# Scan bodies of 32 states, 19 products on the vector engine, three of eight input blocks by a diagonal, half of y copied by the scalar engine

## The chip, the cores and the metric

The kernel runs on one core of a Trainium2 chip. Its engines are PE (matmuls, and the weight loads PEld that go with them), DVE (vector), ACT (scalar), POOL (GpSimd) and SP, which here only issues transfers. A time is that of one execution on the device in microseconds, and a kernel's figure is the median of several executions.

## The reference, cut to what matters

The model is one decoder layer: a Mamba mixer, cross attention and a mixture of experts. The change lies in the mixer, and nearly all of it in its scan:

```
u      = silu(conv(xi) + conv_b)                # 2 x 1024 tokens x 512 channels
delta  = softplus(dt_r @ W_dt + b_dt)
A      = -exp(A_log)                            # 512 channels x 64 states
for t in tokens:
    dA = exp(delta[t] * A)
    h  = h * dA + (delta[t] * u[t]) * B[t]      # h: channels x 64 states
    y[t] = sum over states of h * C[t]
y = (y + u * D) * silu(z);  out = y @ W_out
```

The inputs are drawn at random: x has 2 sequences of 1024 tokens with 256 features, B and C have 64 values a token.

## The kernel before, in words

The first stage (`stage_mixer_in`) computes u, delta, the gates silu(z), and duT, which is delta * u with the tokens on the partitions. It stores the gates, C and a table `diag_dram` in DRAM. For each state and each of the last `DIAG` = 2 of the 8 blocks of 128 tokens, the table holds B of those tokens on the diagonal of a 128x128 block; ACT's queue clears the table from a zeroed part of duT (`clear`, L468), then SP scatters the values of B into it, for the first sequence with one transfer for 4 states and one block (L360), for the second with one transfer a state during the second quarter (`next_diagonal`, L788).

The scan (`stage_scan`) goes over 4 quarters (2 sequences x 2 halves of the channels), in each over 64 states, and for each state over 2 blocks of 128 channels: 512 tiles of 128 channels x 1024 tokens. For a tile the engines do this:

- ACT scales the first 6 blocks of duT by B of the state (`inT`, L856, once for both tiles of a state) and forms `decay` = exp(delta * A) (L862).
- PE brings the 6 blocks into the layout channels x tokens by a transpose each (L882), and forms the last 2 by a matmul of duT with the diagonal `B_diag` (L887). Both fill one of two PSUM banks `inp`. In the trace a float32 matmul is two records, a transpose is one.
- DVE runs the recurrence over the 1024 tokens (L973) into one of four buffers `state` (the trace names them x).
- POOL multiplies it by C (L1052) into `prod`. A tile whose number in the body is in `DVE_PRODS` is multiplied by DVE instead (L981), after the scan of the next tile.
- PE adds the product into `yT` in PSUM (`add_up`, L896). In tiles 12 to 27 of a quarter it also adds a sixteenth of u * D each (`add_skip`, L905).

PE writes the inputs of tile i + 3 ahead of the sum of tile i. SP loads the rows of C and the diagonal of a state into one of 4 buffers each (L809, L802). A body is `BODY` = 16 states, 32 tiles, with one product on DVE, tile 17. Of a quarter's 4 bodies PE, DVE and SP have the first and the last written out and run the middle two in a loop; ACT and POOL loop over all four.

At the opening of the next quarter DVE copies y of the last one out of yT in two halves behind tile 2 (`take`, L988), PE waits for both before it sums tile 0, turns y back (`back`, L910), and DVE multiplies it by the gates ahead of tiles 8 and 10 (`gated`, L996). After the last quarter the same happens once more, between matmuls with W_out (`project`, L942). The order of the work on each engine is the order in which the code is written; only semaphores hold an engine back.

Of the kernel before, what the change touches and what calls it, by code (L numbers as in the profile page):

```python
# [22 lines left out]
P = 128  # L23
# [14 lines left out]
QM = 2  # L38
QD = MB // QM
QUARTERS = NB * QD  # L40
DIAG = 2
# [642 lines left out]
def stage_scan(nc, io, mem):  # L684
# [8 lines left out]
    BODY = 16  # L693
# [10 lines left out]
    DVE_PRODS = (17,)  # L704
    POOL_TURN, DVE_TURN = TILES - len(DVE_PRODS), len(DVE_PRODS)
# [4 lines left out]
    with ExitStack() as ctx:  # L710
# [8 lines left out]
        inT = [sb(f"inT{i}", [P, BB, QM * P]) for i in range(N_T)]  # L719
# [47 lines left out]
        def product(eng, at, i):  # L767

            back, j = divmod(i, TILES)
            pool_before = sum(1 for t in range(j + 1) if t not in DVE_PRODS)  # L770
            dve_before = j + 1 - pool_before
            if j in DVE_PRODS:
                eng.wait_ge(prod_dve, (at.turns + back) * DVE_TURN + dve_before + DVE_PROD_FREE)
            else:
                eng.wait_ge(prod_done, (at.turns + back) * POOL_TURN + pool_before + PROD_FREE)
# [9 lines left out]
        def _(sp):  # L785
# [5 lines left out]
            def loads(at, opening=False, last=False):  # L791

                quarter, b, turn = at.quarter, at.b, at.turn
                for n in range(BODY):
                    freed = QM * ((n - N_C) % BODY) + QM - 1
                    if freed in DVE_PRODS:
                        product(sp, at, QM * (n - N_C) + QM - 1)
                    else:
                        sp.wait_ge(in_full, at.tiles + QM * (n - N_C) + QM + IN_FREE)
# [7 lines left out]
                    product(sp, at, QM * (n - N_C) + (QM - 1 if freed not in DVE_PRODS else 0))  # L807
                    row = mem["C_dram"][b, bass.ds(turn * BODY + n, 1), :]
                    sp.dma_start(C_all[n % N_C][:], row.broadcast_to([P, L])).then_inc(row_in[n % N_C], 16)  # L809
                    if n % SUB == SUB // 2 and not (last and quarter == QUARTERS - 1 and n > SUB):  # L810
# [5 lines left out]
            for quarter in range(QUARTERS):  # L816
# [4 lines left out]
                with nc.sync.Fori(1, TURNS - 1) as turn:  # L821
                    loads(Turn(quarter, turn))
# [22 lines left out]
        def _(act):  # L845
            warm(nc, mem, ACT.Exp, warmed)
            for quarter in range(QUARTERS):
                with nc.scalar.Fori(0, TURNS) as turn:
                    at = Turn(quarter, turn)
                    for n in range(BODY):  # L850
                        s, col = divmod(n, SUB)
                        if col == 0:
                            act.wait_ge(cols_in, at.subs * COL_LOADS + (s + 1) * COL_LOADS)
                        act.wait_ge(in_full, at.tiles + QM * (n - N_T) + QM + IN_FREE)
                        for c in range(ACT_CH):
                            last = nc.scalar.activation(inT[n % N_T][:, c, :], chunks(quarter)[:, c, :], ACT.Identity,  # L856
                                                        scale=B_now[s][:, c, col:col + 1])
                        last.then_inc(inT_act, 1)
                        for k in range(QM):
                            i = QM * n + k  # L860
                            act.wait_ge(scan_done, at.tiles + i - N_DECAY + 1 + SCAN_FREE)
                            nc.scalar.activation(decay[i % N_DECAY][:], mem["delta"][:, at.b, at.half * QM + k, :], ACT.Exp,  # L862
                                                 scale=rates_now[s][:, k, col:col + 1]).then_inc(decay_done, 1)

        @block.tensor
        def _(pe):
# [80 lines left out]
            for quarter in range(QUARTERS):  # L947
                turn_of(Turn(quarter, 0), first=True)
                with nc.tensor.Fori(1, TURNS - 1) as turn:
                    turn_of(Turn(quarter, turn))  # L950
# [14 lines left out]
        def _(dve):  # L965
# [17 lines left out]
            def take(quarter):  # L983

                dve.wait_ge(summed, (quarter + 1) * NS * QM + SUM_FREE)
                for j in range(Y_HALVES):
                    cs = slice(j * BB // Y_HALVES, (j + 1) * BB // Y_HALVES)
                    nc.vector.tensor_copy(chunks(quarter)[:, cs, :], yT[:, cs, :]).then_inc(yT_taken, 1)  # L988
# [9 lines left out]
            def steps(at, first=False, last=False):  # L998

                for i in range(TILES):  # L1000
# [3 lines left out]
                    if i - 1 in DVE_PRODS:  # L1004
# [916 lines left out]
```

## Time and profile before

| | us |
|---|---|
| median of 3 runs | 1718.34 (1718.11 to 1722.38) |
| the profiled execution's own time | 1720.45 |
| its span, first to last instruction | 1718.6 |
| POOL busy, products of the scan | 1174.4 in 496 |
| DVE busy, scans | 1140.1 in 512 |
| PE busy over the span | 1591.8 (93%) |
| ACT busy over the span | 1374.0 (80%) |

A line of the timeline merges instructions of one form that follow one another on an engine: start, time from the first's start to the last's end, engine, line, operation, tiles, count, and in brackets how long the engine had been idle before and what ended that. The duration of one instruction overlaps the next one's start a little, so paces are read from starts: the time of a row less one duration, over the count less one. C_all, B_diag and the like stand without their buffer numbers.

### The profile page before, as it was taken

Reading aid. Unit: us, or ns where it says so; the run is one execution under the profiler, and the core shown is the slowest. Engines: PE = TensorE matmul, PEld = TensorE weight load, DVE = VectorE, ACT = ScalarE, POOL = GpSimd, SP = SyncE. Lnnn points to the kernel's source line nnn. Section 1 sums busy time; section 2 is a strip of 40 time slices with the busy share of each in tenths; the row PEclk is TensorE's granted clock in tenths of the full one; section 3 lists DMA queues with packets and bytes.
Section 4 is the critical chain, followed back from the end, with each engine's and each line's share of the span. In section 5 each row is a group of like instructions: output and inputs, shape, how many; then the busy total and the mean of one; then the engine's idle time right before and its main releaser. Section 6 shows DMA issues by size and latency. Waiting matters only on the chain. (4 is left out here: it accounts for less than half of the span.)

```text
span 1718.6 us, 33800 instructions
## 1 busy us (share of the span) xinstructions
PE 1591.8 (93%) x11508; PEld 1372.7 (80%) x11508; DVE 1492.9 (87%) x1237; ACT 1374.0 (80%) x2396; POOL 1292.9 (75%) x593
## 2 busy tenths in 40 slices
PE   7977999999899999989999998999999989999896
PEld 3635988888898888889888888988888867777684
DVE  7798999999999999999999999999999555555466
ACT  5887999999899999989999998999999043332242
POOL 0025999999999999999999999999999112222533
PEclk9988999999999999999999999999999999998999
DMA  5814444444544545554445454444444464000573
GB/s 166 136 55 148 139 146 148 137 151 143 180 137 142 144 144 145 149 165 138 146 139 150 143 159 144 142 147 145 145 145 146 147 184 170 0 1 17 180 208 123
DMA packets 197183, 236.14 MB, mean 137 GB/s; under 512 B 81764, under 2 KB 159296, under 8 KB 196817
## 3 DMA queue, kind: packets, MB, share of 16 engines
q1 hardware_dynamic: 185793, 217.86, 41.5%
q0 software_dynamic: 3072, 8.39, 1.6%
q10 hardware_dynamic: 8208, 8.39, 1.5%
q8 instruction: 73, 1.20, 0.3%
q14 instruction: 37, 0.30, 0.1%
HBM read 199.46 MB, written 34.11 MB: 136 GB/s over the span
## 5 line engine op out<-in xcount | busy, mean ns | idle before, releaser
L1052 POOL TENSOR_TENSOR prod<-x,C_all 128x1024 f32<-128x1024 f32 x496 | 1174.4, 2418 | 24.8 <-DVE x L973 23.7
L973 DVE TENSOR_TENSOR_SCAN x<-decay,inp 128x1024 f32<-128x1024 f32 x512 | 1140.1, 2273 | 19.2 <-PE inp L887 8.9
L856 ACT ACTIVATE inT<-duT,B_now 128x256 f32<-128x256 f32 x1536 | 640.0, 496 | 21.4 <-PE inp L887 13.9
L896 PE MATMUL yT<-ident,prod 128*128 128x128 f32 x4096 | 549.7, 277 | 48.0 <-DVE duT L988 6.9
L862 ACT ACTIVATE decay<-delta,rates_now 128x1024 f32<-128x1024 f32 x512 | 557.5, 1137 | 2.6 <-DVE x L973 2.6
L896 PEld LDWEIGHTS yT<-ident,prod 128*128 128x128 f32 x4096 | 448.6, 141 | 106.8 <-POOL prod L1052 96.7
L882 PE MATMUL inp<-ident,inT 128*128 128x128 f32 x3072 | 427.6, 276 | 19.3 <-ACT inT L856 11.1
L882 PEld LDWEIGHTS inp<-ident,inT 128*128 128x128 f32 x3072 | 346.3, 141 | 45.8 <-DVE x L973 24.5
L887 PE MATMUL inp<-B_diag,duT 128*128 128x128 f32 x2048 | 313.1, 275 | 0.4 <-DMA C_all<-C_dram 0.4
L887 PEld LDWEIGHTS inp<-B_diag,duT 128*128 128x128 f32 x2048 | 269.6, 192 | 0.8 <-DMA C_all<-C_dram 0.8
L1250 POOL TENSOR_TENSOR p<-p,den 128x1232 f32<-128x1232 f32 x16 | 36.0, 2251 | 117.2 <-DVE den L1203 117.2
L681 POOL TENSOR_TENSOR xn<-delta,u 128x1024 f32<-128x1024 f32 x8 | 18.8, 2353 | 121.9 <-DVE delta L628 121.9
L1290 PE MATMUL o_ps<-vo_in,pT 128*128 128x256 f32 (+1 forms) x320 | 71.7, 379 | 0.0
L1448 POOL DMA_INDIRECT delta<-eo_dram,slot x32 | 31.1, 972 | 53.9 <-DMA eo_dram<-eo 44.8
L1266 PE MATMUL s_ps<-G,xT 128*128 128x385 f32 (+1 forms) x192 | 70.2, 515 | 0.9 <-ACT xT L1135 0.9
L1148 ACT ACTIVATE pT<-pT_ps 128x512 f32<-128x512 f32 (+1 forms) x48 | 21.9, 489 | 57.5 <-PE pT_ps L1278 56.8
L1290 PEld LDWEIGHTS o_ps<-vo_in,pT 128*128 128x128 f32 (+1 forms) x320 | 59.6, 190 | 7.4
L419 PE MATMUL mm<-xnT,w_in 128*128 128x512 f32 x128 | 62.4, 643 | 2.2 <-ACT xnT L452 1.7
L1266 PEld LDWEIGHTS s_ps<-G,xT 128*128 128x128 f32 x192 | 35.6, 192 | 27.7 <-issue 13.3
L419 PEld LDWEIGHTS mm<-xnT,w_in 128*128 128x128 f32 x128 | 25.8, 208 | 33.0 <-issue 29.9
L1197 DVE SCALAR_TENSOR_TENSOR p<-s_ps,upper 128x385 f32<-128x385 f32 (+1 forms) x48 | 27.8, 584 | 27.9 <-PE s_ps L1266 27.7
L1441 POOL DMA_INDIRECT xs_dram<-x,slot x32 | 31.5, 983 | 24.7 <-DVE slot L1561 15.2
(189 smaller groups left out, 1121.6 us busy)
## 6 DMA issues: line engine op xcount, KB each, us to landing
C_all<-C_dram SPq DMA_DIRECT2D x256, 512.0 KB, 3.8
B_diag<-diag_dram SPq DMA_DIRECT2D x256, 128.0 KB, 3.6
diag_dram<-duT ACTq DMA_DIRECT2D x1, 8192.0 KB, 26.4
xs_dram<-zero SPq DMA_DIRECT2D x2, 2944.0 KB, 17.6
eo_dram<-eo SPq DMA_DIRECT2D x46, 128.0 KB, 2.3
xs<-xs_dram SPq DMA_DIRECT2D x22, 256.0 KB, 3.6
sz_dram<-sz SPq DMA_DIRECT2D x8, 512.0 KB, 2.9
sz_q<-sz_dram SPq DMA_DIRECT2D x4, 1024.0 KB, 7.6
```

Of the source, the lines that this page charges most:

```text
L419: last = nc.tensor.matmul(o[:, cols], w_in[:, k, j * P:(j + 1) * P], xnT[b][:, k, cols], start=(k == 0), stop=(k == KD - 1))
L856: last = nc.scalar.activation(inT[n % N_T][:, c, :], chunks(quarter)[:, c, :], ACT.Identity, scale=B_now[s][:, c, col:col + 1])
L862: nc.scalar.activation(decay[i % N_DECAY][:], mem["delta"][:, at.b, at.half * QM + k, :], ACT.Exp, scale=rates_now[s][:, k, col:col + 1]). ...
L882: nc.tensor.transpose(bank(at, i)[:, c * P:(c + 1) * P], inT[n % N_T][:, c, k * P:(k + 1) * P], mem["ident"][:])
L887: last = nc.tensor.matmul(bank(at, i)[:, c * P:(c + 1) * P], chunks(quarter)[:, c, k * P:(k + 1) * P], B_diag[n % N_C][:, c - ACT_CH, :], ...
L896: last = nc.tensor.matmul(yT[:, c, k * P:(k + 1) * P], prod[i % N_PROD][:, c * P:(c + 1) * P], mem["ident"][:], start=start and c % 2 == 0 ...
L973: nc.vector.tensor_tensor_scan(state[i % N_STATE][:], decay[i % N_DECAY][:], bank(at, i)[:], 0.0, ALU.mult, ALU.add).then_inc(scan_done, 1)
L1052: nc.gpsimd.tensor_tensor(prod[i % N_PROD][:], state[i % N_STATE][:], C_all[n % N_C][:], ALU.mult).then_inc(prod_done, 1)
L1250: nc.gpsimd.tensor_tensor(p[s][:], p[s][:], den[s][:].unsqueeze(2).broadcast_to([P, H, S2]), ALU.mult).then_inc(p_done, 1)
L1266: last = nc.tensor.matmul(s_ps[g][:, 0:(h1 - h0) * S2], xT[s % 2][:, k, :], mem["G"][:, batch(s), k, h0 * S2:h1 * S2], start=(k == 0), sto ...
L1290: last = nc.tensor.matmul(o_ps[s % 2][:], pT[0:w, c, :], vo[0:w, batch(s), c, :], start=(c == 0), stop=(c == HJ_CHUNKS - 1))
L1441: nc.gpsimd.indirect_dma_start(mem[f"xs_dram{b}"], bass.IndirectOffsetOnAxis(ap=slot[b][:, k, i:i + 1], axis=0), x[:, b * BB + i, :], None ...
```

## The change

- `DIAG` goes from 2 to 3: PE forms three of the eight blocks by a diagonal matmul and transposes five, ACT scales five. The table in DRAM has three blocks a state, and the zeroed part of duT is 384 columns wide.
- `BODY` goes from 16 to 32 states. A quarter has 2 bodies of 64 tiles. PE, DVE, SP and POOL have them all written out; ACT keeps a loop of one round for the second body.
- `DVE_PRODS` is a list for each of the 8 bodies: tiles 13, 33 and 53, but in the first body of quarters 1 to 3 tile 49 alone, and in the last body tile 63 too.
- Of y, DVE copies the first half and ACT the second (`take_half`), on ACT behind the decays of the third state of the next quarter.

```
-DIAG = 2
+DIAG = 3
...
-    BODY = 16
+    BODY = 32
...
-    DVE_PRODS = (17,)
-    POOL_TURN, DVE_TURN = TILES - len(DVE_PRODS), len(DVE_PRODS)
+    DVE_PRODS = [(49,), (13, 33, 53)] * QUARTERS
+    DVE_PRODS[0] = (13, 33, 53)
+    DVE_PRODS[-1] = (13, 33, 53, TILES - 1)
...
+            def take_half(quarter):
+
+                cs = slice(BB // Y_HALVES, BB)
+                act.wait_ge(summed, (quarter + 1) * NS * QM + SUM_FREE)
+                nc.scalar.activation(chunks(quarter)[:, cs, :], yT[:, cs, :], ACT.Copy).then_inc(yT_taken, 1)
...
+                    if first and at.quarter and n == 2:
+                        take_half(at.quarter - 1)
...
             for quarter in range(QUARTERS):
                 turn_of(Turn(quarter, 0), first=True)
-                with nc.tensor.Fori(1, TURNS - 1) as turn:
-                    turn_of(Turn(quarter, turn))
                 turn_of(Turn(quarter, TURNS - 1), last=True)
...
-                for j in range(Y_HALVES):
-                    cs = slice(j * BB // Y_HALVES, (j + 1) * BB // Y_HALVES)
-                    nc.vector.tensor_copy(chunks(quarter)[:, cs, :], yT[:, cs, :]).then_inc(yT_taken, 1)
+                cs = slice(0, BB // Y_HALVES)
+                nc.vector.tensor_copy(chunks(quarter)[:, cs, :], yT[:, cs, :]).then_inc(yT_taken, 1)
...
-                    if i - 1 in DVE_PRODS:
+                    if i and on_dve(at, i - 1):
                         multiply(at, i - 1)
                     if first and at.quarter and i == 2:
                         take(at.quarter - 1)
+                if on_dve(at, TILES - 1):
+                    multiply(at, TILES - 1)
...
-                with nc.gpsimd.Fori(0, TURNS) as turn:
+                for turn in range(TURNS):
```

On DVE, around the opening of quarter 1, the program before has this order (x<-decay,inp is a scan, duT<-yT the copy of y, u<-inp,sz_q a gate):

```order
L973 SCALAR_TENSOR_TENSOR x<-decay,inp 128x1024 x16
L988 COPY duT<-yT 128x4x256 x2
L973 SCALAR_TENSOR_TENSOR x<-decay,inp 128x1024 x5
L996 TENSOR_TENSOR u<-inp,sz_q 128x1024
L973 SCALAR_TENSOR_TENSOR x<-decay,inp 128x1024 x2
L996 TENSOR_TENSOR u<-inp,sz_q 128x1024
L973 SCALAR_TENSOR_TENSOR x<-decay,inp 128x1024 x9
L981 TENSOR_TENSOR prod<-x,C_all 128x1024
L973 SCALAR_TENSOR_TENSOR x<-decay,inp 128x1024 x13
```

and now, with the lines of the changed kernel, this:

```order
L997 TENSOR_TENSOR prod<-x,C_all 128x1024
L989 SCALAR_TENSOR_TENSOR x<-decay,inp 128x1024 x12
L1003 COPY duT<-yT 128x4x256
L989 SCALAR_TENSOR_TENSOR x<-decay,inp 128x1024 x5
L1011 TENSOR_TENSOR u<-inp,sz_q 128x1024
L989 SCALAR_TENSOR_TENSOR x<-decay,inp 128x1024 x2
L1011 TENSOR_TENSOR u<-inp,sz_q 128x1024
L989 SCALAR_TENSOR_TENSOR x<-decay,inp 128x1024 x41
L997 TENSOR_TENSOR prod<-x,C_all 128x1024
L989 SCALAR_TENSOR_TENSOR x<-decay,inp 128x1024 x28
```

One of the two copies is gone from DVE, the products on DVE stand 24 scans apart across a body's end and 48 in the opening body, and the gates have kept their places.

On PE, in the first body, a tile before the first skip product and one with it had these rows (inp<-ident,inT transposes, inp<-B_diag,duT diagonal matmuls, yT<-ident,prod sums, yT<-skip_diag,u the skip product):

```order
L882 MATMUL inp<-ident,inT 128x128 x6
L887 MATMUL inp<-B_diag,duT 128x128 x2
L896 MATMUL yT<-ident,prod 128x128 x8
L905 MATMUL yT<-skip_diag,u 128x128
L882 MATMUL inp<-ident,inT 128x128 x6
L887 MATMUL inp<-B_diag,duT 128x128 x2
```

and now have these:

```order
L900 MATMUL inp<-ident,inT 128x128 x5
L905 MATMUL inp<-B_diag,duT 128x128 x3
L914 MATMUL yT<-ident,prod 128x128 x8
L923 MATMUL yT<-skip_diag,u 128x128
L900 MATMUL inp<-ident,inT 128x128 x5
L905 MATMUL inp<-B_diag,duT 128x128 x3
```

In every tile one transpose has become a diagonal matmul; the sums and the skip products stand where they stood.

On ACT, at the opening of quarter 1, the copy of y now stands behind the decays of the third state:

```order
L866 ACTIVATE inT<-duT,B_now 128x256 x5
L872 ACTIVATE decay<-delta,rates_now 128x1024 x2
L856 ACTIVATE duT<-yT 128x4x256
L866 ACTIVATE inT<-duT,B_now 128x256 x5
L872 ACTIVATE decay<-delta,rates_now 128x1024 x2
```

Before, each inT had six activations there, and ACT had no copy of y.

## Rows read from the trace of the kernel before

**Rows 1.** Timeline of DVE, five stretches: start, us, engine, line, operation, count [idle].
```profile
151.63 35.08 DVE L973 TENSOR_TENSOR_SCAN x<-decay,inp 128x1024 f32<-128x1024 f32 x16 [4.72 <-PE inp L887]
186.98 6.96 DVE L973 TENSOR_TENSOR_SCAN x<-decay,inp 128x1024 f32<-128x1024 f32 x3 [0.27 <-PE inp L887]
...
415.44 35.01 DVE L973 TENSOR_TENSOR_SCAN x<-decay,inp 128x1024 f32<-128x1024 f32 x16
...
492.46 1.20 DVE L981 TENSOR_TENSOR prod<-x,C_all 128x1024 f32<-128x1024 f32 x1
...
748.92 2.33 DVE L988 COPY duT<-yT 128x1024 f32<-128x1024 f32 x2
...
763.84 4.47 DVE L973 TENSOR_TENSOR_SCAN x<-decay,inp 128x1024 f32<-128x1024 f32 x2 [0.36 <-PE inp L887]
...
1307.84 28.41 DVE L973 TENSOR_TENSOR_SCAN x<-decay,inp 128x1024 f32<-128x1024 f32 x13
```

**Rows 2.** Busy us (x instructions) per engine, PE clock, DMA share, GB/s.
```profile
500.00:600.00 100.00, 96.18 (x807) 89.02 (x805) 98.98 (x47) 99.15 (x176) 99.88 (x44) 1.00 0.50 145
```

**Rows 3.** Timeline of POOL, start of the scan.
```profile
154.10 39.73 POOL L1052 TENSOR_TENSOR prod<-x,C_all 128x1024 f32<-128x1024 f32 x17 [12.87 <-DVE x L973]
```

**Rows 4.** Timeline of ACT and of PE's weight loads, full lead.
```profile
400.40 2.51 ACT L856 ACTIVATE inT<-duT,B_now 128x256 f32<-128x256 f32 x6
...
402.81 2.17 ACT L862 ACTIVATE decay<-delta,rates_now 128x1024 f32<-128x1024 f32 x2
402.83 0.86 PEld L896 LDWEIGHTS yT<-ident,prod 128*128 128x128 f32 x8 [0.32 <-POOL prod L1052]
```

**Rows 5.** Timeline of POOL, opening of quarter 1.
```profile
458.96 9.38 POOL L1052 TENSOR_TENSOR prod<-x,C_all 128x1024 f32<-128x1024 f32 x4 [1.45 <-DVE x L973]
469.26 4.71 POOL L1052 TENSOR_TENSOR prod<-x,C_all 128x1024 f32<-128x1024 f32 x2 [0.91 <-DVE x L973]
475.20 16.44 POOL L1052 TENSOR_TENSOR prod<-x,C_all 128x1024 f32<-128x1024 f32 x7 [1.23 <-DVE x L973]
492.62 8.03 POOL L1052 TENSOR_TENSOR prod<-x,C_all 128x1024 f32<-128x1024 f32 x3 [0.98 <-DVE x L973]
```

**Rows 6.** Timeline of POOL, opening of quarter 2.
```profile
766.21 4.72 POOL L1052 TENSOR_TENSOR prod<-x,C_all 128x1024 f32<-128x1024 f32 x2 [0.79 <-DVE x L973]
772.15 16.42 POOL L1052 TENSOR_TENSOR prod<-x,C_all 128x1024 f32<-128x1024 f32 x7 [1.23 <-DVE x L973]
```

**Rows 7.** All instructions of POOL's line 1052.
```profile
L1052 POOL TENSOR_TENSOR prod<-x,C_all x496: 2341/2384/3342, 154.1 to 1338.2; 128x1024 f32<-128x1024 f32 x166
```

**Rows 8.** Timeline of PE's weight loads, a tile with a skip product.
```profile
486.10 0.69 PEld L882 LDWEIGHTS inp<-ident,inT 128*128 128x128 f32 x6
...
486.75 0.53 PEld L887 LDWEIGHTS inp<-B_diag,duT 128*128 128x128 f32 x4
...
487.20 0.91 PEld L896 LDWEIGHTS yT<-ident,prod 128*128 128x128 f32 x8
...
488.07 0.30 PEld L905 LDWEIGHTS yT<-skip_diag,u 128*128 128x128 f32 x2
```

**Rows 9.** First stage: the clearing's landing (last number), timelines of SP and ACT.
```profile
diag_dram<-duT ACTq DMA_DIRECT2D x1, 8192.0 KB, 26.4
...
62.24 22.94 SPq L360 DMA_DIRECT2D diag_dram<-B  x32
...
98.84 38.03 SPq L350 DMA_DIRECT2D sz_dram<-sz  x7
...
122.88 1.94 ACT L474 ACTIVATE sz<-mm 128x1024 f32<-128x1024 f32 x2
```

**Rows 10.** The page's group of diagonal weight loads: busy, mean ns, idle before.
```profile
L887 PEld LDWEIGHTS inp<-B_diag,duT 128*128 128x128 f32 x2048 | 269.6, 192 | 0.8 <-DMA C_all<-C_dram 0.8
```

**Rows 11.** Timeline behind the last scan.
```profile
1336.86 3.62 PE L942 MATMUL inp<-w_out,u 128*128 128x256 f32 x16
...
1342.26 2.36 DVE L988 COPY duT<-yT 128x1024 f32<-128x1024 f32 x2 [6.02 <-PE yT L896]
```

## What the change does to the time: the prediction

> **What bounds the kernel now.** I read the page's head first, then the busy share of a stretch inside the scan, then the costliest groups, and then the order of time of POOL, DVE and PE one by one. The reader is to see three things. First, the scans run from 151.63 to 1307.84 + 28.41 = 1336.25 [rows 1], 1185 us of the whole, and in it four engines are over 96% busy at once [rows 2], so shares of busy time don't tell the bound. Second, the paces do. POOL starts one product per (39.73 - 2.39) / 16 = 2.334 us [rows 3], the same behind a loop's end as within a body. DVE, when nothing holds it, starts one scan per (35.01 - 2.26) / 15 = 2.18 us [rows 1]. So in the stretches without extras DVE gains 0.155 us a tile on POOL. I call "lead" the time from the end of a scan to the start of its product on POOL. At the start of quarter 0 it grows from 0.2 us by 0.155 a tile for 14 tiles and stops near 2.4, when DVE's first wait on PE appears (0.27 at 186.98) [rows 1]: with a full lead DVE, ACT (2.41 us for six blocks and 2.17 for two decays of a state, nearly without a gap) and PE all march at POOL's pace, and PE waits 0.32 us a tile for the product [rows 4]. Third, POOL is kept from that pace only by DVE. A product formed on DVE stretches the one on POOL beside it: three products from 492.62 take 8.03 us where they would take 2 x 2.334 + 2.38 = 7.05, so 0.98, call it 1.0 [rows 5]. And POOL waits for scans where DVE does other work at the opening of quarters 1 to 3: 1.45 + 0.91 + 1.23 + 0.98 = 4.57 us in quarter 1 [rows 5], 0.79 + 1.23 and again about 1 in quarter 2 [rows 6], quarter 3 alike. That is 10.6 us in three openings.
>
> The ledger of POOL from its first product at 154.10 to its last at 1338.2 [rows 3, 7] is then 495 starts x 2.334 = 1155.3, 16 stretches of 1.0 = 16, openings 10.6, together 1181.9 of 1184.1; the 2.2 left are small waits (0.1 to 0.3) ahead of DVE's products.
>
> **The change part by part.** *Shares of products.* DVE forms 3+3, 1+3, 1+3, 1+4 = 19 instead of 16, POOL 493 instead of 496. POOL's own time falls by 3 x 2.334 = 7.0 and three stretches come back, 3.0: net 4.0. On DVE each costs 1.20 [rows 1]. Per body of 64 tiles, DVE needs 64 x 2.18 = 139.5 plus 3.6 for three products = 143.1, POOL 61 x 2.334 + 3 = 145.4. So POOL stays the bound of a whole body with 2.3 us to spare. Within a body a product on DVE uses the lead up: it skips a tile for POOL (2.33) and takes 1.20 of DVE while POOL is stretched by 1.0, so it ends the lead at 0.1, and if the lead was L before, POOL waits about 2.2 - L. From there it takes 14 to 15 tiles to fill. The products stand 20 tiles apart, enough, save where PE slows the refilling (below).
>
> *Openings.* One half of y goes to ACT, so DVE's copying falls from 2.33 us [rows 1] to 1.2; each gate keeps its 1.20 plus the 0.36 in which DVE waits for PE to fill the bank again [rows 1], and PE needs 0.11 more for that: 1.67. There is no DVE product until tile 49. From the product at tile 53 of the body before, the lead at tile 2 is 0.1 + 11 x 0.155 = 1.8; less the copy 0.8 at tile 3; 1.3 at tile 7; the first gate takes it to 0.1 and POOL waits 0.3; the second, two tiles on, makes it wait 1.67 + 0.1 - 0.23 - 0.155 = 1.4. That is 1.7 an opening, 5.1 for three, instead of 10.6: 5.5 saved. ACT's half costs 1.1 by its nearest row (half of 2.17, an activation over as many elements [rows 4]); ends 1.0 and 2.3. It gives up one block of 2.41 / 6 = 0.40 us in each of 256 states, 103 us in all, so ACT has 0.4 us of air in each 4.67, and its half is hidden unless it doubles; then PE's first sum of the quarter is 1.2 late, at most 3.6 in all.
>
> *PE.* A tile has 6 transposes, 2 matmuls of two passes, 8 sums: 18 loads from 486.10 to 488.07 = 0.1095 each [rows 8], a pass as dear as a transpose. Now it has 5, 3 and 8: 19 loads, 2.08 us. It hides in the 0.32 of [rows 4] and lowers the full lead by 0.11, so every DVE product met at full lead costs POOL some 0.1 more: 16 x 0.1 = 1.6. In the 16 tiles of each quarter with a skip product it is 21 loads = 2.30 us against POOL's 2.334: no loss, but the refilling drops from 0.155 to 0.03 a tile. In quarter 0 this hits the product at 33: lead 0.1 + 13 x 0.03 + 5 x 0.155 = 1.3, a wait of 0.9. Ends for a load pair: 0 (all in the wait) and 0.16 a tile if a pass costs 0.53 / 4 = 0.13.
>
> *Transfers.* A diagonal is 192 KB instead of 128 beside C's 512, 10% more at a DMA share of 0.50 [rows 2]; behind the first rows PE never waits for one [rows 10], so nothing; ends 0 and +3. In the first stage the clearing takes 26.4 x 1.5 = 39.6 us [rows 9], 13.2 later; then SP issues 48 scatters instead of 32 at 22.94 / 32 = 0.72 [rows 9], 11.5 more. SP, past its scatters at 85.2, is past them by 110 at the latest, where the next store of a gate is due at 98.84 [rows 9]. That store is late by 11 us and frees a buffer ACT asks for in its gates from 122.9 on [rows 9]: hidden, with some 9 us left, and one for one beyond. The first scan waits for the first rows (0.8 in all [rows 10]), now behind a larger diagonal, and for one more matmul at PE's low clock: +0.7; ends 0 and 1.5.
>
> *Loops.* POOL, PE, DVE and SP lose theirs. POOL's 39.73 for 17 and all bodies behind show no gap at a body's end, so I take 0; ends -2 and +2. By the Trainium skill (Runtime: NRT & Kernel Launch, Instruction fetch mechanics) a taken branch out of the fetched window stalls the engine until its code is there; by that rule the change would give something at each of POOL's 12 jumps, but the trace shows none of it on POOL.
>
> *The end.* What follows the last scan is PE's: project starts 0.6 after it and takes 3.62, then two sums, and the copy of y begins at 1342.26 [rows 11], but PE is back in project until 1345.7, later than both halves of the copy. So the halved copy gains nothing here, and the last product on DVE neither; what counts is the end of the last scan.
>
> **Sum.** POOL from first to last product: 492 x 2.334 = 1148.3, 18 stretches 18.0, openings 5.1, small waits 3.0 (1.6, quarter 0's 0.9 and 0.5 for the rest) = 1174.4. The last product on POOL is now tile 510, with a lead of 0.1 + 7 x 0.155 = 1.2; the last scan ends 2.18 - 1.2 = 1.0 after its start: 154.1 + 0.7 + 1174.4 + 1.0 = 1330.2, against 1336.25: -6.1. The profiled execution had 1720.45 us (1.85 beside the span); it becomes 1714.4. The median of the runs shown is 1718.34, 2.1 under the profiled one; less 6.1 that is 1712.2, and I forecast 1712.
>
> A rule that speaks against the change: two products at once. The row shows 0.98 of stretch for a DVE product of 1.20 that began 0.16 before POOL's [rows 5, 1]. The Trainium skill (SBUF — State Buffer, Who interferes with whom) has DVE with two SBUF inputs and GpSimd share a port under an exclusive lock, whoever issues first keeping it for the whole instruction. By that POOL would lose 1.04, which is 1 us more in the sum; and a gate, with one input in PSUM, nothing; the trace agrees in this, with 4.71 for two products beside a gate [rows 5].
>
> **The rivals.**
> *The lock turned round, 0.07.* If DVE's product is issued while one of POOL runs, DVE waits for it. In the trace it didn't (1.20, the one at 492.46 [rows 1]). With products at other leads it could: half of POOL's on average, 1.2. A body of three then costs DVE 139.5 + 3 x 2.4 = 146.7, 1.3 over POOL's, five bodies 6.5: 1718. Against it: a shorter full lead makes DVE's product come later, when POOL's is over.
> *The openings stay as dear, 0.17.* The gates, not the copy, cause 2.0 of the 3.0 in quarter 2 [rows 6]. If a copy by ACT comes late, or PE's first sum does, only part of 5.5 comes: 2 to 3 less, 1715.
> *POOL never late, 0.10.* If the openings and the first body cost nothing, 5 to 6 more: 1706.5. For it speaks that DVE alone needs 512 x 2.18 + 19 x 1.20 + 3 x (1.2 + 2 x 1.67) = 1153 us of the 1179 from first to last scan; against it that two gates stand two tiles apart.
> *PE sets the pace in the skip stretches (slower), 0.13.* 64 tiles with 21 loads. 2.30 holds only if PE never waits. If it waits in each for a scan or product, as its 0.32 elsewhere [rows 4], a tile is 2.58 to 2.62 instead of 2.334, 64 x 0.26 = 17, less 6: 1729; half of it, 1720. It decides from 0.03 + 6.1 / 64 = 0.13 us of waiting a tile. Against it: 18 to 20 loads run without a gap in [rows 8].
> *Transfers or code late, 0.05:* +3 to +5 over the forecast, 1716.
> *As worked out, 0.48:* 1712, its own range 1709 to 1716.
>
> **How the numbers follow.** 0.3% of 1718.34 is 5.2 us, about what a measurement of this kernel tells from no change; faster means under 1713.2. The forecast lies 1 us under that, so of its 0.48 I give 0.35 to faster and 0.13 to no change; POOL never late adds 0.10 to faster; dear openings 0.04 to faster and 0.13 to no change, the lock 0.07 to no change, transfers 0.04 to it and 0.01 to slower, PE 0.03 to it and 0.10 to slower. Faster 0.49, same 0.40, slower 0.11. The range runs from 1706 (never late) to 1722 (half of PE's case).
>
> **What would show it.** POOL: 493 products, pace 2.334, waits of 0.3 and 1.4 at each opening and none of 1.45. Nineteen DVE products of 1.20. PE: 19 loads in 2.08 us, 2.30 with skip, the wait for products down from 0.32 to 0.2. ACT with waits of 0.4 a state. First scan at 152.3, last one over at 1330. The forecast is wrong if POOL's pace isn't 2.334 throughout, if the DVE products exceed 1.3 us, if gaps of POOL in tiles 12 to 27 of a quarter sum to over 1 us, or if ACT's gates near 123 wait.

## The result, and the profile after

The changed kernel takes 1714.62 us (median of 20 runs, 1712.32 to 1720.13) against 1719.62 of the kernel before in the same sessions (20 runs, 1716.46 to 1727.21). The ratio is 0.9971 with a 95% interval of 0.9961 to 0.998: 5.0 us or 0.29% faster. The profiled execution had 1712.72 us and a span of 1710.9, against 1720.45 and 1718.6.

One busy row of the changed kernel, with columns as in [rows 2], and the costliest groups of its page (busy us, mean ns, idle time before and what ended most of it):

```profile
500.00:600.00 100.00, 99.31 (x846) 93.47 (x846) 99.08 (x46) 91.82 (x154) 99.78 (x44) 1.00 0.56 158
```

```profile
L1067 POOL TENSOR_TENSOR prod<-x,C_all 128x1024 f32<-128x1024 f32 x493 | 1165.3, 2426 | 24.5 <-DVE x L989 13.8
...
L866 ACT ACTIVATE inT<-duT,B_now 128x256 f32<-128x256 f32 x1280 | 540.6, 498 | 94.1 <-PE inp L905 93.6
...
L914 PEld LDWEIGHTS yT<-ident,prod 128*128 128x128 f32 x4096 | 451.8, 141 | 54.7 <-POOL prod L1067 47.1
```

POOL is as full as before, PE has gone from 96.2 to 99.3% of the stretch, its wait for products from 96.7 us in all to 47.1, and ACT now waits 94 us: the work taken from ACT went into air on ACT and out of the air on PE, and the bound is where it was.

The place that the forecast rested on is the opening of a quarter. POOL's timeline of the changed kernel at the opening of quarter 1, to be read beside [rows 5]:

```profile
449.60 16.36 POOL L1067 TENSOR_TENSOR prod<-x,C_all 128x1024 f32<-128x1024 f32 x7
466.58 4.70 POOL L1067 TENSOR_TENSOR prod<-x,C_all 128x1024 f32<-128x1024 f32 x2 [0.62 <-issue]
472.63 39.67 POOL L1067 TENSOR_TENSOR prod<-x,C_all 128x1024 f32<-128x1024 f32 x17 [1.36 <-issue]
```

Two waits of 0.62 and 1.36 where there were four of 1.45, 0.91, 1.23 and 0.98. (Where the code is written out, the profile often puts POOL's waits for a scan down to "issue"; they end 0.13 us after the end of the scan that the product needs.) DVE's side of it:

```profile
450.14 1.20 DVE L1003 COPY duT<-yT 128x1024 f32<-128x1024 f32 x1
451.26 2.28 DVE L989 TENSOR_TENSOR_SCAN x<-decay,inp 128x1024 f32<-128x1024 f32 x1
453.75 8.82 DVE L989 TENSOR_TENSOR_SCAN x<-decay,inp 128x1024 f32<-128x1024 f32 x4 [0.21 <-PE inp L905]
462.48 1.20 DVE L1011 TENSOR_TENSOR u<-inp,sz_q 128x1024 f32<-128x1024 f32 x1
464.16 4.46 DVE L989 TENSOR_TENSOR_SCAN x<-decay,inp 128x1024 f32<-128x1024 f32 x2 [0.48 <-PE inp L905]
```

One copy instead of two, the gates where they were, and behind each gate 0.48 of waiting for PE instead of the 0.36 of [rows 1], the 0.11 of the third diagonal.

The time from POOL's first to its last product can be split up in any of the traces, one trace a kernel: the number of starts times the pace (the mean of the intervals between starts that neither a stretch nor a wait lengthens, some 450 in each), the intervals lengthened behind a product on DVE (stretch), the waits in tiles 0 to 11 of quarters 1 to 3 (openings) and the other waits, nearly all ahead of a product on DVE. The sums below are made so, in us.

| kernel | products on DVE | first scan | last scan over | first to last product | pace | starts x pace | stretch | openings | other waits | from last scan to the end |
|---|---|---|---|---|---|---|---|---|---|---|
| before | 16 | 151.6 | 1336.2 | 1184.1 | 2.3343 | 1155.5 | 15.9 | 8.0 | 4.6 | 382.4 |
| changed | 19 | 153.1 | 1330.1 | 1173.6 | 2.3275 | 1145.1 | 16.8 | 6.3 | 5.4 | 380.7 |
| unrolled | 16 | 148.7 | 1331.3 | 1182.0 | 2.3331 | 1154.9 | 15.6 | 6.5 | 5.0 | 379.4 |
| diag3 | 16 | 151.7 | 1336.1 | 1183.8 | 2.3269 | 1151.8 | 15.8 | 9.6 | 6.5 | 381.0 |
| shares | 19 | 151.0 | 1336.0 | 1181.5 | 2.3332 | 1147.9 | 17.6 | 13.8 | 2.1 | 379.5 |
| half_y | 16 | 149.2 | 1328.4 | 1178.6 | 2.3334 | 1155.0 | 15.9 | 2.9 | 4.8 | 385.3 |
| no_dve_products | 0 | 153.1 | 1347.9 | 1194.3 | 2.3263 | 1188.7 | 0 | 5.5 | 0 | 383.9 |
| product_first | 19 | 153.0 | 1375.4 | 1218.6 | 2.3269 | 1144.8 | 0 | 6.2 | 67.5 | 382.8 |
| product_psum | 19 | 153.8 | 1334.5 | 1177.4 | 2.3267 | 1144.8 | 0 | 5.7 | 27.0 | 383.9 |
| dense | 26 | 152.3 | 1320.7 | 1164.9 | 2.3275 | 1128.9 | 23.3 | 6.2 | 6.6 | 383.5 |
| dense_diag2 | 26 | 151.7 | 1319.5 | 1164.3 | 2.3336 | 1131.8 | 24.5 | 4.9 | 3.1 | 384.8 |
| act_six | 19 | 153.0 | 1330.1 | 1173.7 | 2.3276 | 1145.2 | 16.8 | 6.2 | 5.6 | 384.2 |

Two columns vary from trace to trace: the first scan (148.7 to 151.7 in kernels with two diagonals), since SP's first transfer of the stage starts anywhere between 142.2 and 145.5, and what follows the last scan (379.4 to 385.3, though its code is the same but for the last copy of y and the last product). So a single execution says nothing to better than 3 us of the whole. The distance from first to last product is steadier (1173.6 and 1173.7 in changed and act_six), and it is by this distance that the parts are compared. It has one part that comes and goes, 1.5 us in the trace of the kernel before, as unrolled shows below; and the profiled execution of unrolled, at 1712.43 us, was the fastest of its ten, whose median is 1721.79.

### The profile page after: what moved, and what is told of

It reads as the page before. It is cut to its first block and busy times, and to the rows that moved or that the text cites. A ratio compares the mean times of both kernels' runs of the same rounds, so it can differ in the third digit from the quotient of the medians.

```text
span 1710.9 us, 31420 instructions
## 1 busy us (share of the span) xinstructions
PE 1627.3 (95%) x12020; PEld 1427.9 (83%) x12020; DVE 1491.2 (87%) x1236; ACT 1293.7 (76%) x2144; POOL 1283.4 (75%) x590
## 5 line engine op out<-in xcount | busy, mean ns | idle before, releaser
L1067 POOL TENSOR_TENSOR prod<-x,C_all 128x1024 f32<-128x1024 f32 x493 | 1165.3, 2426 | 24.5 <-DVE x L989 13.8
L989 DVE TENSOR_TENSOR_SCAN x<-decay,inp 128x1024 f32<-128x1024 f32 x512 | 1138.6, 2272 | 15.8 <-PE inp L905 9.2
L866 ACT ACTIVATE inT<-duT,B_now 128x256 f32<-128x256 f32 x1280 | 540.6, 498 | 94.1 <-PE inp L905 93.6
L914 PEld LDWEIGHTS yT<-ident,prod 128*128 128x128 f32 x4096 | 451.8, 141 | 54.7 <-POOL prod L1067 47.1
L905 PE MATMUL inp<-B_diag,duT 128*128 128x128 f32 x3072 | 428.1, 276 | 1.6 <-DMA C_all<-C_dram 1.6
L905 PEld LDWEIGHTS inp<-B_diag,duT 128*128 128x128 f32 x3072 | 384.6, 192 | 2.0 <-DMA C_all<-C_dram 2.0
L900 PE MATMUL inp<-ident,inT 128*128 128x128 f32 x2560 | 370.1, 275 | 14.0 <-DVE x L989 8.8
L900 PEld LDWEIGHTS inp<-ident,inT 128*128 128x128 f32 x2560 | 287.8, 141 | 35.9 <-issue 12.2
L1793 PE MATMUL ebank<-w_gu,xsT 128*128 x184 | 48.6, 387 | 0.3 <-ACT xsT L1487 0.3
```

What stands on the lines that cost most here:

```text
L866: last = nc.scalar.activation(inT[n % N_T][:, c, :], chunks(at.quarter)[:, c, :], ACT.Identity, scale=B_now[s % 2][:, c, col:col + 1])
L900: nc.tensor.transpose(bank(at, i)[:, c * P:(c + 1) * P], inT[n % N_T][:, c, k * P:(k + 1) * P], mem["ident"][:])
L905: last = nc.tensor.matmul(bank(at, i)[:, c * P:(c + 1) * P], chunks(quarter)[:, c, k * P:(k + 1) * P], B_diag[n % N_C][:, c - ACT_CH, :], ...
L914: last = nc.tensor.matmul(yT[:, c, k * P:(k + 1) * P], prod[i % N_PROD][:, c * P:(c + 1) * P], mem["ident"][:], start=start and c % 2 == 0 ...
L989: nc.vector.tensor_tensor_scan(state[i % N_STATE][:], decay[i % N_DECAY][:], bank(at, i)[:], 0.0, ALU.mult, ALU.add).then_inc(scan_done, 1)
L1067: nc.gpsimd.tensor_tensor(prod[i % N_PROD][:], state[i % N_STATE][:], C_all[n % N_C][:], ALU.mult).then_inc(prod_done, 1)
```

## The experiments

**unrolled: loops alone.**

```
-DIAG = 3
+DIAG = 2
-    DVE_PRODS = [(49,), (13, 33, 53)] * QUARTERS      (and its two exceptions)
+    DVE_PRODS = [(17, 49)] * (2 * QUARTERS)
...          both halves of y copied by DVE, as before
```

> The kernel before with its bodies of 32 states written out on PE, DVE, SP and POOL, one product on DVE at tiles 17 and 49 of a body of 64, so on the same tiles as before, two diagonal blocks, y copied by DVE alone. Theory (loops cost POOL nothing): the ledger of the kernel before, first product at 154.1, last scan over at 1336.2 +- 0.5, openings 10.6 us of waits. Rival (each loop's jump costs fetching time, hidden in the sum so far): the last scan is over 2 us or more earlier, and the small waits ahead of DVE's products fall.

Measured: ratio to the kernel before 1.0004 (0.9985 to 1.0022). From first to last product 1182.0 against 1184.1. Of the 2.1, 1.5 is one wait, the 1.45 of [rows 5] at tile 4 of quarter 1, which this trace doesn't have. What makes it is PE's clock. Here are the busy rows (columns as in [rows 2]) behind the copy of y at the opening of quarter 1, in the kernel before and in unrolled, and PE's weight loads there, in the same order (sum of tile 0, inputs of tile 4):

```profile
453.00:456.00 3.00, 3.00 (x15) 3.00 (x15) 1.90 (x1) 2.12 (x3) 3.00 (x2) 0.50 0.56 182
450.00:453.00 3.00, 3.00 (x28) 3.00 (x29) 2.91 (x2) 2.13 (x3) 3.00 (x3) 1.00 0.63 177
```

```profile
452.75 1.57 PEld L896 LDWEIGHTS yT<-ident,prod 128*128 128x128 f32 x8 [2.48 <-DVE duT L988]
454.31 1.30 PEld L882 LDWEIGHTS inp<-ident,inT 128*128 128x128 f32 x6
455.59 0.78 PEld L887 LDWEIGHTS inp<-B_diag,duT 128*128 128x128 f32 x4
...
449.91 0.86 PEld L909 LDWEIGHTS yT<-ident,prod 128*128 128x128 f32 x8 [2.49 <-DVE duT L999]
450.73 0.69 PEld L895 LDWEIGHTS inp<-ident,inT 128*128 128x128 f32 x6
451.39 0.53 PEld L900 LDWEIGHTS inp<-B_diag,duT 128*128 128x128 f32 x4
```

In the kernel before the granted clock fell to 0.50, the lower of its two levels, a load took 0.21 us instead of 0.11, and the inputs of tile 4 came 1.6 us later behind the copy. PE had stood idle for the copy for 2.3 us at each opening of before, diag3 and unrolled alike; the clock fell in one of three openings of before, in one of three of diag3 and in none of unrolled. Nine openings are too few to say whether the loops have a part in that.

The small waits haven't fallen (5.0 against 4.6), and the ratio has 1 well inside. So written-out bodies gave POOL nothing that can be told. The last scan was over 5 us earlier than the number I gave, because the first scan was 2.9 us earlier and that wait was missing; that is by the letter the rival's first sign, but neither part of it lies at a jump on POOL.

**diag3: the third diagonal alone.**

```
-DIAG = 2
+DIAG = 3                    # in the kernel before
```

> The kernel before with three diagonal blocks and nothing else. Theory: it costs. First scan 1.4 us later (as in the changed kernel, 153.1 against 151.6); full lead 0.1 shorter, so 16 products on DVE met with 0.1 more of waiting (1.6); 0.11 more at each of six gates (0.7); refilling slower with the skip products of quarter 0, whose product 17 comes late (0.5 to 1): last scan over at 1340 to 1341. Rival (POOL's shorter pace of the changed kernel, 2.328 against 2.334 us, comes from ACT or PE doing less or other work beside it): pace 2.328 here too, 3.4 us less, last scan over at 1337.

Measured: 1.0014 (0.9998 to 1.003). From first to last product 1183.8, 0.3 less than before. Waits rose as the theory says (openings and others 12.6 to 16.1) and POOL's pace fell as the rival says (2.3343 to 2.3269, 3.7 in 495 starts). Of the 3.5 more in waits, 0.3 is the wait at tile 4 of quarter 1, again at the low clock. The two cancel: both were right and neither sum was. The first scan began at 151.7, not 1.4 late.

**shares: bodies of 32 and the new shares alone.**

```
-DIAG = 3
+DIAG = 2                    # in the changed kernel
...          both halves of y copied by DVE, as before
```

> The changed kernel with two diagonal blocks and y copied by DVE alone: bodies of 32 states and the new shares of products. Theory (shares carry the gain): POOL 492 x 2.334 = 1148.3, 18 stretches of 0.95 = 17, openings 3 x 2.6 = 8 (copy 2.3, gates 1.56, no product at 17), small waits 1: 1174 from 154.1, last scan over at 1329. Rival (the diagonal was needed, since ACT at 2.24 us a tile can't follow DVE at 2.18 while it refills its lead, with products every 20 tiles): ACT without a gap, refilling at 0.09 a tile instead of 0.155, POOL waits 0.5 to 1 at every product on DVE and the last scan is over at 1337 or later.

Measured: 0.9978 (0.9964 to 0.9992). From first to last product 1181.5: 0.5 less than unrolled, and 7.5 more than the theory's 1174. The small waits are down to 2.1, so the refilling was fast enough and the rival (ACT) is out; the loss is in the openings, 13.8 us. POOL and DVE at the opening of quarter 1:

```profile
428.29 23.34 POOL L1065 TENSOR_TENSOR prod<-x,C_all 128x1024 f32<-128x1024 f32 x10
452.02 2.36 POOL L1065 TENSOR_TENSOR prod<-x,C_all 128x1024 f32<-128x1024 f32 x1 [0.39 <-DVE x L986]
456.36 2.37 POOL L1065 TENSOR_TENSOR prod<-x,C_all 128x1024 f32<-128x1024 f32 x1 [1.99 <-PE yT L911]
459.26 7.05 POOL L1065 TENSOR_TENSOR prod<-x,C_all 128x1024 f32<-128x1024 f32 x3 [0.53 <-DVE x L986]
```

```profile
447.42 2.32 DVE L1001 COPY duT<-yT 128x1024 f32<-128x1024 f32 x2
449.67 2.27 DVE L986 TENSOR_TENSOR_SCAN x<-decay,inp 128x1024 f32<-128x1024 f32 x1
453.94 2.29 DVE L986 TENSOR_TENSOR_SCAN x<-decay,inp 128x1024 f32<-128x1024 f32 x1 [2.00 <-PE inp L902]
```

The product on DVE at tile 53 leaves a lead of 1.8 us when the copy comes. PE may not sum tile 0 before both halves are out, and has stood idle for them for 2.9 us; the inputs of tile 4 stand behind that sum. The clock and PE's loads there:

```profile
450.00:453.00 3.00, 3.00 (x15) 3.00 (x15) 1.94 (x1) 1.92 (x2) 2.61 (x2) 0.50 0.84 224
```

```profile
449.80 1.57 PEld L911 LDWEIGHTS yT<-ident,prod 128*128 128x128 f32 x8 [3.08 <-DVE duT L1001]
451.35 1.30 PEld L897 LDWEIGHTS inp<-ident,inT 128*128 128x128 f32 x6
452.63 0.98 PEld L902 LDWEIGHTS inp<-B_diag,duT 128*128 128x128 f32 x4
```

The sum and the inputs take 3.81 us where unrolled's rows show 2.01 at the full clock, and that 1.8 is nearly all of the 2.00 for which DVE stands idle. In this kernel the clock fell at all three openings, each time behind 2.9 us of idle PE. POOL waited 2.0, 1.7 and 1.4 us at tile 4 and 0.6 at tile 5 of quarter 1, 5.7 in all; without them the openings would be at 8.1, the theory's 8. So DVE's idle time is the low clock's doing, not the order of the work by itself.

The trace doesn't explain the timed gain, though. The ratio is 3.8 us (1.4 to 6.2), but the last scan is over only 0.2 us before that of the kernel before; the rest of the difference between the two profiled executions lies behind the scan. How often the clock falls in the executions that weren't profiled isn't known.

**half_y: half of y on ACT alone.**

```
+                    if first and at.quarter and n == 2:
+                        take_half(at.quarter - 1)       # in the kernel before
...
-                for j in range(Y_HALVES):
-                    cs = slice(j * BB // Y_HALVES, (j + 1) * BB // Y_HALVES)
+                cs = slice(0, BB // Y_HALVES)
```

> The kernel before with half of y copied by ACT and nothing else. Theory: DVE's copy takes 1.2 instead of 2.33, so POOL waits 1.1 less at each opening, and the extra 1.5 of quarter 1, where PE lay idle for the copy, goes: openings 6 instead of 10.6, last scan over at 1332. Rival (ACT has no air with six blocks, 2.41 + 2.17 of 4.67 us a state, and its copy makes it late): DVE waits for decays behind the copy, 1.1 us each, openings as before and the last scan over at 1336.

Measured: 0.9982 (0.9965 to 0.9999). From first to last product 1178.6, 5.5 less than before and 3.4 less than unrolled, which has no wait at tile 4 either. By the traces it is the largest effect of a single part; by the ratios it is no larger than that of shares (0.9978). POOL at the opening of quarter 1:

```profile
438.66 30.38 POOL L1064 TENSOR_TENSOR prod<-x,C_all 128x1024 f32<-128x1024 f32 x13
469.95 16.42 POOL L1064 TENSOR_TENSOR prod<-x,C_all 128x1024 f32<-128x1024 f32 x7 [0.92 <-DVE x L986]
487.37 12.70 POOL L1064 TENSOR_TENSOR prod<-x,C_all 128x1024 f32<-128x1024 f32 x5 [1.00 <-DVE x L986]
```

Of the four waits of [rows 5], those at the copy and at the first gate are gone; with the product at tile 17 behind them 2.0 an opening are left, 6.0 in all, the theory's number. PE stands idle for the copy for only 1.2 us, and the granted clock is 1.00 at all three openings. ACT's copy made nothing late although ACT still scaled six blocks, so the rival is out.

**no_dve_products: all 512 products on POOL.**

```
-    DVE_PRODS = [(49,), (13, 33, 53)] * QUARTERS      (and its two exceptions)
+    DVE_PRODS = [()] * (2 * QUARTERS)
```

> The changed kernel with all 512 products on POOL. Theory (a product on DVE is worth 2.33 less 0.92 of stretch less 0.2 to 0.3 of waiting = 1.2 net): POOL 511 x 2.328 = 1189.6, openings 3 x (2.1 at most, with a fuller lead at their start 1.3) = 4 to 6, no stretch: 1194 to 1196 from first to last product, the last scan over at 1350, about 20 us later than in the changed kernel. Rival (the stretch is not DVE's doing but the records'): all intervals 2.33 and no more than 3 us of difference.

Measured: 1.0089 (1.0058 to 1.012). From first to last product 1194.3, 20.7 more than changed, that is 1.1 us for each of 19 products; the last scan is over 17.8 later, 2 less than I said, since DVE now has its lead at the end. No interval has the 0.93 any more. The theory holds.

**product_first: DVE's product ahead of the next scan.**

```
                 for i in range(TILES):
...
+                    if i and on_dve(at, i - 1):
+                        dve.wait_ge(in_full, at.tiles + i + 1 + IN_FREE)
+                        multiply(at, i - 1)
                     scan(at, i)
-                    if i and on_dve(at, i - 1):
-                        multiply(at, i - 1)
```

> The changed kernel with DVE's product of tile i ahead of the scan of tile i + 1 instead of behind it. Now it comes about when POOL starts the product of tile i - 1, or within it. Theory (a lock, whoever is first holds it, for products with both inputs in SBUF): either DVE's instruction grows from 1.2 to up to 3.5 us, waiting for POOL's product, or POOL's is stretched by about 1.1; where DVE waits, the lead is used up by 2.3 more, POOL waits that long, and the last scan is over 10 to 40 us later. Rival (they share bandwidth, no lock): DVE's stays near 1.2 to 1.3 and POOL's is stretched by about 0.9 wherever they overlap.

Measured: 1.0246 (1.0214 to 1.0277), the last scan over 45 us later. The 19 products on DVE and the 493 on POOL (ns: least, median, most; first and last start):

```profile
L997 DVE TENSOR_TENSOR prod<-x,C_all x19: 2031/3284/3300, 183.9 to 1375.4; 128x1024 f32<-128x1024 f32 x19
```

```profile
L1068 POOL TENSOR_TENSOR prod<-x,C_all x493: 2339/2377/2482, 155.5 to 1374.0; 128x1024 f32<-128x1024 f32 x165
```

The same instruction of DVE now takes 3.28 instead of 1.20 us, and no product of POOL is stretched. Moved by one scan, it meets a product of POOL that has begun before it, and it is DVE that stands still. That is a lock held by whoever comes first, and sharing is out. It also shows the price of the order: 3.5 us of waiting on POOL for each of 18 products on DVE (62.6 of the 67.5), where the changed kernel pays 0.93 + 0.2. The other 4.9 are waits of 0.1 to 0.6 a few tiles behind nine of these products, where the granted clock had fallen, as here:

```profile
341.20:344.60 3.40, 3.00 (x14) 3.04 (x15) 2.81 (x3) 2.09 (x2) 3.02 (x2) 0.50 0.54 190
```

**product_psum: the same with one input in PSUM.**

```
+                nc.vector.tensor_tensor(prod[...], state[...], bank(at, i + 1), ALU.mult)   # instead of C_all; the product is then a wrong one
```

> As product_first, but DVE's 19 products (18 of them) read the bank of the next tile's input in PSUM instead of C in SBUF: that operand is wrong, the work the same in size. Theory (only two inputs in SBUF hold POOL up): DVE's takes 1.2 each, no interval of POOL is stretched; POOL's intervals are 2.33 but for waits for a late scan, of which the product on DVE now costs 2.2 - lead + about 1.2. Rival (any DVE product beside POOL costs it, or the stretch is POOL waiting for the scan behind the product): intervals behind a DVE product still 0.9 longer with POOL's own duration at 3.3.

Measured: 1.0001 (0.9985 to 1.0017), from first to last product 1177.4.

```profile
L997 DVE TENSOR_TENSOR prod<-x,inp x18: 1220/1222/1223, 185.0 to 1311.5; 128x1024 f32<-128x1024 f32 x18
L997 DVE TENSOR_TENSOR prod<-x,C_all x1: 2531/2531/2531, 1334.5 to 1334.5; 128x1024 f32<-128x1024 f32 x1
```

```profile
L1068 POOL TENSOR_TENSOR prod<-x,C_all x493: 2353/2382/2518, 156.2 to 1333.6; 128x1024 f32<-128x1024 f32 x165
```

With one input in PSUM, DVE's product takes 1.22 us at the very place where it took 3.28, and POOL's longest is 2.52. The one product that kept both inputs in SBUF, the last, took 2.53. POOL waits about 1.4 for the later scan instead (its page puts these waits down to PE's sums, but they end 0.13 us after the scan's end). The theory holds: the lock belongs to two inputs in SBUF.

**dense: 26 products on DVE.**

```
-    DVE_PRODS = [(49,), (13, 33, 53)] * QUARTERS
-    DVE_PRODS[0] = (13, 33, 53)
-    DVE_PRODS[-1] = (13, 33, 53, TILES - 1)
+    DVE_PRODS = [(37, 53), (5, 21, 37, 53)] * QUARTERS
+    DVE_PRODS[0] = (9, 37, 53)
+    DVE_PRODS[-1] = (5, 21, 37, 53, TILES - 1)
```

> The changed kernel with 26 products on DVE instead of 19: tiles 5, 21, 37 and 53, in openings 37 and 53, in the first body 9, 37 and 53, in the last body 63 too. Theory (each product more is worth 1.1 to 1.2 us while 15 tiles lie between, less where a skip stretch or an opening lies in between): 7 more are worth 5 to 8, last scan over at 1323 to 1325, median 0.3 to 0.45% under the changed kernel. Rival (the lead isn't full after 16 tiles, nor at an opening 11 tiles behind a product, and DVE becomes the bound): waits at every product rise to 1 us and the openings cost 3 to 4 each; the last scan is over at 1329 or later.

Measured: 1703.96 us against 1718.9 of the kernel before, ratio 0.9911 (0.9886 to 0.9935). The last scan is over at 1320.7, 9.5 us before the changed kernel's. The waits ahead of DVE's products have stayed at 0.2 to 0.3 with 16 tiles between them; only tile 9 of the first body, where the lead was not yet full, cost 1.0. Seven products more brought 8.7 us from first to last product, 1.2 each: a little over the theory's 5 to 8, with the last scan over 2.3 us before its 1323, and in time 0.6% under the changed kernel instead of 0.3 to 0.45. Nothing of the rival shows.

**dense_diag2: the same with two diagonals.**

```
-DIAG = 3
+DIAG = 2                    # in dense
```

> The kernel with 26 products on DVE (dense) and half of y on ACT, but with two diagonal blocks instead of three. Theory (with the traces so far: three diagonals shorten POOL's pace by 0.0065 us, 3.2 in 485 starts, and lengthen the waits at each DVE product by 0.1, 2.6 in 26, and each gate's by 0.1, 0.6): from first to last product within 1.5 us of dense's 1164.9, the first scan 1 us earlier behind the stage's end, no difference that can be timed. Rival (ACT with six blocks needs 2.24 us a tile at the least, while with 26 products the mean tile is down to 2.28, so ACT or the refilling gives out): ACT without waits, waits of 0.5 us and more at DVE's products, 5 us or more longer than dense.

Measured: 0.9898 (0.9877 to 0.992), 1704.82 us against 1721.42; from first to last product 1164.3, 0.6 less than dense. ACT's waits ahead of its scalings shrink to 8.7 us in all, but the small waits at DVE's products are 3.1 in all, not more. The theory holds: at this density the third diagonal is worth nothing either, and ACT with six blocks still keeps up.

**act_six: ACT's load put back.**

```
-                    for c in range(ACT_CH):
+                    for c in range(ACT_CH + 1):          # the sixth block is read by nobody
```

> The changed kernel with ACT scaling six blocks of each state as before, the sixth read by nobody: PE does what it does in the changed kernel, ACT what it did before. Theory (POOL's pace of 2.3275 against 2.3345 us hangs on ACT's load): pace 2.333 to 2.335, first to last product 3.4 us longer than 1173.6. Rival (it hangs on PE, which does 3 matmuls for 2): pace 2.327 to 2.328, the distance 1173 to 1175. In both ACT's waits, 94 us before its scalings, fall to under 20.

Measured: 0.9962 (0.9939 to 0.9984), pace 2.3276, first to last product 1173.7, ACT's waits 11.6 us. ACT's load makes no difference at all; the theory falls.

## Why the prediction was right, and where not

The forecast was 1712 us, from a fall of 6.1; measured is a fall of 5.0 to 1714.6, inside the range of the likeliest case (1709 to 1716). At 0.29% it lies just on the "no change" side of the 0.3% that I had set, which had 0.40 of the chances against 0.49 for faster; the interval of the ratio leaves 1 out.

- *POOL sets the pace, DVE's lead decides its waits.* Right. The kernel with the product behind the scan, the one without products on DVE and the dense one all follow the ledger to 1 to 3 us. The last scan of the changed kernel was over at 1330.1, where I had 1330.2, but that closeness is luck: POOL began 0.7 us later than I had it, and the distance was 0.8 shorter.
- *The ledger from first to last product*, 1174.4 said and 1173.6 found, is right as a sum of errors that cancel. The pace was 2.3275, not 2.334 (3.2 less); the stretch 0.93, not 1.0 (1.2 less); the small waits 5.4, not 3.0, since a DVE product at full lead cost 0.2 to 0.3 and not 0.13 (2.4 more); the openings 6.3, not 5.1, with 0.7 instead of 0.3 at the first gate (1.2 more), as DVE waited 0.21 us for PE's inputs at tile 4 (the row at 453.75).
- *Openings as 5.5 saved.* The size is right: half_y alone saved 5.5 against the trace of the kernel before. But I had taken all of the 10.6 as DVE's own time. 1.45 of it was PE's low clock behind its idle time for the copy, which came in only one of the three openings, and which half of the copy on ACT took away (the clock was 1.00 at the openings of half_y and of the changed kernel, where PE was idle for 1.2 and 1.7 us). The prediction has no term for the clock at the openings.
- *Shares as 4.0 net.* Here a step failed: the term was priced as if it could be added to any kernel. (The sum takes 5.0, not 4.0: it has 18 stretches, two more than the 16 before, since no product of POOL stands behind the last one.) Alone, on top of unrolled, the new shares brought 0.5 in the traces (1182.0 to 1181.5). The product at tile 53 shortens the lead, PE stands idle for the copy for 2.9 us instead of 2.3, and the low clock behind that cost 5.7 at the three openings. With half of the copy gone PE is idle for 1.7, the clock stays up and the shares bring their gain; half_y brings its own without them.
- *PE.* Right: 19 loads hide, 21 loads in a skip tile fit under POOL's pace. PE's loads of a skip tile, and the start of the next:

```profile
483.76 0.58 PEld L900 LDWEIGHTS inp<-ident,inT 128*128 128x128 f32 x5
484.31 0.75 PEld L905 LDWEIGHTS inp<-B_diag,duT 128*128 128x128 f32 x6
484.97 0.91 PEld L914 LDWEIGHTS yT<-ident,prod 128*128 128x128 f32 x8
485.85 0.30 PEld L923 LDWEIGHTS yT<-skip_diag,u 128*128 128x128 f32 x2
486.07 0.58 PEld L900 LDWEIGHTS inp<-ident,inT 128*128 128x128 f32 x5
```

  From 483.76 to 486.07 are 2.31 us and there is no idle time between, so the slower rival had no ground; POOL ran 17 products through that stretch without a wait (the row at 472.63). The price at tile 33 of quarter 0 (0.9 said) was 0.87.
- *The third diagonal.* I had it as a cost of some 3 us (1.6, 0.9, the gates); it does cost that, and POOL's shorter pace, which I hadn't seen coming, pays it back: three diagonals were 0.3 shorter than two in diag3 against before, and 0.6 longer in dense against dense_diag2.
- *First scan 0.7 later.* It was 1.4 later in this pair, but SP's first transfer of the stage varies by 3 us among the traces. Counted from SP's first transfer of the stage it is 7.1 to 8.3 us with three diagonals and 6.4 to 7.2 with two, so about 1 us later; the bound of 1.5 held.
- *The lock turned round.* Real, and shown by product_first. In the kernel before it was there in a trace: four of the 16 products on DVE took 1.25 to 1.26 us instead of 1.20, having begun 0.17 us or more before POOL's previous one was over. In the changed kernel it isn't met except once, harmlessly, at the product that DVE forms right behind the last scan:

```profile
L997 DVE TENSOR_TENSOR prod<-x,C_all x19: 1198/1200/2349, 185.9 to 1330.2; 128x1024 f32<-128x1024 f32 x19
```

  That agrees with the Trainium skill (SBUF — State Buffer, Who interferes with whom): an exclusive lock for the instruction's length, and issue order decides who blocks.
- *The end.* I had the last product on DVE as worth nothing there. The copy of y began 5.58 us behind the last scan (1335.72 less 1330.14) instead of 6.02, and half_y, with the halved copy but no such product, has 6.03: so it was worth 0.4.
- *Transfers and loops.* Nothing of them reached POOL as far as the traces tell. The clearing landed 12 us later and the second store of a gate went out at 105.7 instead of 98.8, unnoticed.

So where did the expected gain go? 10.5 us are gone from first to last product in this pair of traces. Of that, the first scan gives back 1.4, and 3 lie in the end of the lead: the last scan comes 1.1 us behind POOL's last start, where before it came 1.9 ahead. What is left, 6.1, is the forecast; the medians of 20 runs each show 5.0, with an interval of 3.4 to 6.7.

## What to carry to other kernels

When several engines are all over 96% busy, shares tell nothing; the paces of starts, and the lead of the producer over the consumer where both run freely, tell the bound and what an extra costs. Moving work from a bound engine to a neighbour is worth its time less what the neighbour takes from the bound engine by holding its port, and it is paid for out of the lead, so moves must stand as far apart as the lead needs to refill, and away from places that need the lead themselves. When one engine's instruction locks out another, its place in the order decides who stands still: against a kernel with no product on DVE, the products gained 1.1 us each behind the scan and lost 1.3 each one scan earlier. And an engine that isn't the bound can cost more than its wait: PE, kept idle for 2.9 us by a copy, came back at half its clock and held the scans up for another 1.8. So look at the granted clock behind each such wait before a wait is put down to the order of the work.

## What the runs showed of the hardware

- A DVE product of 128x1024 float32 with both inputs in SBUF and a product of POOL exclude each other: DVE first, 1.20 us and POOL's is stretched to 3.2 or 3.3; POOL first, DVE's takes up to 3.3, and POOL's is as always. With one input in PSUM neither is touched (1.22 and 2.38).
- A float32 matmul of 128x128 costs PE two slots of 0.11 us, a transpose one, also when 18 to 21 of them follow one another.
- POOL's pace for the same instruction is 2.333 to 2.334 us in all five kernels with two diagonal blocks and 2.326 to 2.328 in all seven with three. ACT's load is not the cause (act_six). What on PE or in the transfers is, no run here tells.
- At the openings the granted clock of PE fell to 0.50, the lower of its two levels, around PE's wait for the copy of y: in all three openings where PE had been idle for 2.9 us (shares), in two of nine where it had been idle for 2.3 (before, diag3, unrolled), and in none of 24 where it had been idle for 1.2 to 1.9 (the eight kernels in which ACT copies half of y). At 0.50 a weight load of 128x128 takes 0.21 us instead of 0.11.
